# The end of the gate-and-up stage: order of the last tile's work, and the places of one quantization piece

**Profiler page.** One profiled execution on the slowest core, in us unless ns is written; L12 is line 12 of the kernel. 1 busy time (PEld: TensorE's weight loads), 2 busy tenths in 40 slices (PEclk: granted clock), 3 DMA queues, 4 the chain that ended last, 5 costly groups with the idle time before them and its releaser, 6 DMA issues.

```text
span 1784.6 us, 28165 instructions
## 1 busy us (share of the span) xinstructions
PE 1757.0 (98%) x8192; PEld 1466.5 (82%) x8192; DVE 1505.5 (84%) x2964; ACT 649.4 (36%) x815; POOL 155.7 (9%) x292
## 2 busy tenths in 40 slices
PE   6999999999999999999999999999999999999999
PEld 5788888888888888888888888888888888888887
DVE  5888988988898888987998888987999898896554
ACT  4433334324433334324433344324433343222321
POOL 5000000110000000010000001011001001000000
PEclk9899999999999999999999999999999999999999
DMA  7655543554655544554555545454554445445553
GB/s 215 196 168 179 169 133 127 182 171 131 192 179 171 156 147 145 168 166 149 181 175 172 162 128 171 154 166 145 159 154 143 141 134 175 154 144 193 188 188 101
DMA packets 161520, 288.87 MB, mean 162 GB/s; under 512 B 17938, under 2 KB 99490, under 8 KB 161074
## 3 DMA queue, kind: packets, MB, share of 16 engines
q1 hardware_dynamic: 149010, 256.96, 44.3%
q0 software_dynamic: 12448, 31.33, 7.4%
HBM read 266.91 MB, written 44.11 MB: 174 GB/s over the span
## 4 chain that ended last, share of the span: by engine, by line
PE 90%; DVE 5%; DMA 2%; issue 1%; ACT 1%; SPq 1%; DVEq 0%; ACTq 0%
PE gate_ps L1110 8%; PE gate_ps L1111 8%; PE gate_ps L1112 8%; PE up_ps L1112 8%; PE up_ps L1110 8%; PE up_ps L1111 8%; PE t_wide L1110 6%; PE t_wide L1112 6%; PE out_ps L1110 6%; PE t_wide L1111 6%; PE out_ps L1112 6%; PE out_ps L1111 6%; PE gate_ps L1140 2%; PE up_ps L1140 2%; PE t_wide L1225 1%
## 5 line engine op out<-in xcount | busy, mean ns | idle before, releaser
L559 ACT ACTIVATE w_hi<-w_raw 128x1024 fp32r<-128x1024 f32 x320 | 342.0, 1069 | 840.2 <-PE up_ps L1112 243.1
L757 DVE TENSOR_TENSOR w_lo<-w_raw,w_hi 128x1024 fp32r<-128x1024 f32 x300 | 366.8, 1223 | 133.5 <-ACT w_hi L559 130.0
L870 DVE COPY_PREDICATED room<-q_mask,code_ps 128x256 f32<-128x256 uint8 (+1 forms) x840 | 362.4, 480 | 2.9
L1110 PE MATMUL gate_ps<-x_both,w_hi 128*128 128x512 f32 (+1 forms) x712 | 282.9, 397 | 8.7 <-DVE x_both L764 8.7
L1112 PE MATMUL gate_ps<-x_both,w_lo 128*128 128x512 f32 (+1 forms) x712 | 279.4, 392 | 0.0
L1111 PE MATMUL gate_ps<-x_both,w_hi 128*128 128x512 f32 (+1 forms) x712 | 279.2, 392 | 0.0
L864 DVE TENSOR_SCALAR q_mask<-room,thr 128x256 uint8<-128x256 f32 (+1 forms) x840 | 273.2, 366 | 0.7
L1110 PE MATMUL up_ps<-x_both,w_hi 128*128 128x512 f32 x672 | 262.7, 391 | 0.2 <-DVE w_lo L757 0.2
L1111 PE MATMUL up_ps<-x_both,w_hi 128*128 128x512 f32 x672 | 262.4, 390 | 0.0
L1112 PE MATMUL up_ps<-x_both,w_lo 128*128 128x512 f32 x672 | 262.4, 390 | 0.0
L1110 PEld LDWEIGHTS gate_ps<-x_both,w_hi 128*128 128x128 f32 x712 | 135.4, 190 | 35.2 <-DVE x_both L764 9.0
(11 more groups left out here) (163 smaller groups left out, 2398.3 us busy)
## 6 DMA issues: line engine op xcount, KB each, us to landing
w_raw<-w_in SPq DMA_DIRECT2D x268, 512.0 KB, 3.8
b_raw<-bgu_gathered SPq DMA_DIRECT2D x261, 128.0 KB, 2.5
w_raw<-weff_scratch SPq DMA_DIRECT2D x32, 512.0 KB, 4.1
bgu_gathered<-bgu_in SPq DMA_DIRECT2D x32, 352.0 KB
x_scratch<-x POOLq DMA_DIRECT2D x32, 256.0 KB, 4.0
out<-x SPq DMA_DIRECT2D x31, 256.0 KB, 2.3
ad_gathered<-ad_in SPq DMA_DIRECT2D x32, 192.0 KB
w_raw<-ad_gathered SPq DMA_DIRECT2D x12, 512.0 KB, 3.5
```

What stands on the lines that cost most here:

```text
L559: return nc.scalar.activation(dst, src, ACT.Copy)
L757: done = nc.vector.tensor_tensor(by_tile(w_lo, c % SLOTS), raw_by_tile(c, last), f32(by_tile(w_hi, c % SLOTS)), ALU.subtract)
L870: add(lambda: nc.vector.copy_predicated(target, q_mask[:, 2 * (i % 3) + chain, 0:width], code_of.to_broadcast([P, width])), after=0, befor ...
L1110: mm(out_ap, w_hi_ap, m_hi, start=start, stop=False)
```

**Old kernel.**

| | us |
|---|---|
| median of 3 runs | 1788.02 (1784.97 to 1788.17) |
| profiled execution, its own time | 1786.19 |
| its span in the profile | 1784.6 |
| TensorE (PE) busy in the span | 1757.0 (98%) |
| VectorE (DVE) busy | 1505.5 (84%) |
| ScalarE (ACT) busy | 649.4 (36%) |
| PE's idle time until b_stack is split, whole execution | 7.0, in 8 waits, longest 3.9 |
| of it at the end of F, in each of the 4 groups | 0.4 |

**Reference program.**

```
gate = x @ W_gate.T + adapter(x, A_gate, B_gate)     # x: 2048 x 1024, F = 2752
up   = x @ W_up.T   + adapter(x, A_up, B_up)
act  = silu(gate) * up
x    = x + act @ W_down.T + adapter(act, A_down, B_down)
w_eff = quantize(weight + delta) * scale + delta     # 1024 x 1024, delta = 2 * lora_B @ lora_A
x    = x + x @ w_eff.T
```

**Change tried.** In the last pair of places of the fifth piece (`at` is 4, `k` is 7) ScalarE rounds the last B tile and does Silu before it rounds the last A_down unit; VectorE splits that B tile and forms the product before it splits the unit. VectorE's 71 quantization steps of the fifth piece are dealt to places 0 to 5, about 12 to a place, where they were dealt to places 0 to 7, about 9 to a place. The other four pieces of F, and all instructions themselves, stay.

```diff
 # ScalarE
                 def pairs(i, at):
                     for k in range(8):
+                        late = at and k == 7
                         act.wait_ge(unit_done, base + i * 8 + (5 + k))
-                        round_unit(8 + at * 8 + k, half + (i - at) * 4)
+                        if not late:
+                            round_unit(8 + at * 8 + k, half + (i - at) * 4)
                         if k % 2 == 1:
                             q = i * 4 + (1 + k // 2)
                             paired(q)
-                            silu_pair(g * FT + q, 1 + k // 2)
-                            round_b(g * LN_B + q + 1, 2 * P)
+                            if late:
+                                round_b(g * LN_B + q + 1, 2 * P)
+                                silu_pair(g * FT + q, 1 + k // 2)
+                                round_unit(8 + at * 8 + k, half + (i - at) * 4)
+                            else:
+                                silu_pair(g * FT + q, 1 + k // 2)
+                                round_b(g * LN_B + q + 1, 2 * P)
                             round_act(g * FT + q, 1 + k // 2, act_hi[:, bass.ds(q, 1), :])
 # VectorE
                 def pairs(i, at):
                     steps = piece_steps(g * NPIECE + i, 256)
                     for k in range(8):
-                        split_unit(8 + at * 8 + k, base + i * 8 + (8 + k))
+                        late = at and k == 7
+                        if not late:
+                            split_unit(8 + at * 8 + k, base + i * 8 + (8 + k))
                         if k % 2 == 1:
                             q = i * 4 + (1 + k // 2)
-                            product(g * FT + q, 1 + k // 2)
-                            split_b(g * LN_B + q + 1, 2 * P)
+                            if late:
+                                split_b(g * LN_B + q + 1, 2 * P)
+                                product(g * FT + q, 1 + k // 2)
+                                split_unit(8 + at * 8 + k, base + i * 8 + (8 + k))
+                            else:
+                                product(g * FT + q, 1 + k // 2)
+                                split_b(g * LN_B + q + 1, 2 * P)
                             split_act(g * FT + q, 1 + k // 2, bass.ds(q, 1))
-                        share(steps, k, 8)
+                        if not at:
+                            share(steps, k, 8)
+                        elif k < 6:
+                            share(steps, k, 6)
```

**Forecast.** The prediction took TensorE, busy 98% of the span, to bound the kernel; removing 0.58 us of wait and about 0.1 us of restart in four groups, 2.4 to 2.8 us together, gave 1785.2 us, from 1782.4 to 1787.6.

**After the run.** New time over old: 0.9986, so close to no change.

With the change the kernel takes 1785.76 us (median of 20 runs, 1783.35 to 1787.12) where the kernel before takes 1787.82 us (20 runs, 1784.97 to 1790.57): a ratio of 0.9986 with a 95% interval of 0.9980 to 0.9993, or 2.5 us (1.3 to 3.6). (The ratio is an estimate from all runs; the medians themselves lie 2.1 us apart.) The span of the profiled execution went from 1784.6 to 1781.9 us.

A forecast was written before the change was run, and what follows sets the result against it.

The forecast's parts named there:

- TensorE bounds the kernel and waits there for one thing: End of F: TensorE, busy 98% of the span, stands still only for the split of the last B tile.
- The sum: 0.58 us of gap by starts and about 0.1 us of slower restart a group, 2.4 to 2.8 us in all: End of F, four groups: the whole wait goes, 0.58 us and about 0.1 us restart each, 2.4 to 2.8 us together.
- ScalarE rounds B 2.7 us sooner: End of F, second group: ScalarE rounds B at 678.33 instead of 681.05, so rounded B is there near 679.4.
- VectorE, crowded in six places, ends the split at 682.6, 1.6 us before TensorE wants it: Second group: VectorE leaves place 5 some 3 us late, at 679, splits other A_down unit until 681.4, B until 682.6.
- About 7 us of room: End of F: the A_down unit split later still has some 7 us before its products.
- It ends slower if the crowded places make VectorE late: End of F: B split ending after 685.4 us, wait growing 0.6 us a group, gives about 1790 us; slower has 0.06.
- What VectorE no longer does after 685 us makes stage D's preparations earlier, where TensorE doesn't wait: After F's end: VectorE, relieved of steps after 685, prepares stage D earlier, where TensorE doesn't wait; no size given.

**Why the prediction was right.**

The main cause, shown: at the end of stage F TensorE stood still for the split of the last B tile, in each of the four groups, and the new order on ScalarE and VectorE took that wait away: VectorE splits that tile ahead of the last A_down unit and of the product, where it did so behind both. From the last gate product to stage D's first product it was 11.6 us a group before and is 10.92 us after, 2.7 us less in four groups; the timed runs gave 2.5 us less (1.3 to 3.6). The forecast was 1785.2 us, from 1782.4 to 1787.6, and most likely within 0.2% of the time before; 1785.76 us were measured, 0.14% less by the ratio.

- *TensorE bounds the kernel and waits there for one thing.* Right. The wait for the B split is gone and no other wait took its place: TensorE's next products, of A_down and of stage D, started without one.
- *The sum: 0.58 us of gap by starts and about 0.1 us of slower restart a group, 2.4 to 2.8 us in all.* Right: 0.65 to 0.69 us a group. The sum itself is a little high: 0.58 us four times is 2.3, with the restart 2.7, so the terms give 2.3 to 2.7 us. The traces bear the restart out: from the first B product to the first A_down product it is 0.95 us behind the wait and 0.85 without one. The bracket in the timeline said 0.42 us; the lost time is read from the starts. The Trainium skill, in "Perfetto Trace Analysis", section "Tensor Engine Instruction (MATMUL, LD_WEIGHTS)", says that the end of a product in a profile is estimated and not seen; the trace agrees, as a record of 0.39 us stands at every 0.23 us, so that an idle time counted from such an end comes out short.
- *ScalarE rounds B 2.7 us sooner.* Too much: in the second group it began at 678.70 us instead of 681.05, 4.95 us ahead of the last gate product's start instead of 2.97, so 2.0 us sooner. It can't begin when the A_down unit did, since b_stack has one buffer and the products of the tile before must have read it; the trace names them as what it waited for. It didn't matter, because VectorE came to the split later still, at 681.83 us.
- *VectorE, crowded in six places, ends the split at 682.6, 1.6 us before TensorE wants it.* Right in kind, with less room: it left the last quantization step at 679.61 us (679 was said), ended the other A_down unit's split at 681.79 (681.4) and the B split at 683.05, and TensorE took it up at 683.88. The room was 0.8 us. (The last A_down unit, split after it, was ready at 685.90 us; its products come 32 products of 0.23 us after 684.73, near 692. About 7 us of room were said, 6.2 were there.)
- *It ends slower if the crowded places make VectorE late.* They cost room but not time. With the quantization moved and the old order kept, TensorE waited 1.0 to 2.3 us a group and the kernel took 1796.5 us instead of 1788.75 (ratio 1.0041, 1.0028 to 1.0055). So this half of the change is a cost that the other half covers.
- *What VectorE no longer does after 685 us makes stage D's preparations earlier, where TensorE doesn't wait.* Right. With the new order alone, and the quantization in its eight places, the kernel gained the same: ratio 0.9987 (0.9978 to 0.9996) beside 0.9986 (0.9980 to 0.9993) for both, with no wait at the end of F either. With both parts the split of stage D's first unit ended at 688.2 us of the second group instead of 690.7, and TensorE began D only at 694.6, so coming earlier bought nothing there. With the new order alone the B split was ready 2.15 us before TensorE took it up, more than with both parts.

That the time hangs on this wait was also shown by making it longer: with nine quantization steps ahead of the B split the waits grew to 4.4 to 4.6 us and the kernel to 1815.3 us (ratio 1.0154, 1.0138 to 1.0169). By the traces, the stretch from the last gate product to stage D's first product changed, over four groups, by -2.7 us with the whole change, -2.7 with the order alone, +8.9 with the quantization alone and +25.3 with the longer wait; the timed runs gave -2.5, -2.3, +7.3 and +27.5 us.

What is left open: whether the moved quantization is worth anything at all. Its gain or loss beside the new order is smaller than these runs resolve. In one profile each, TensorE's waits for B splits at the starts of the second to fourth group came to 0.9 us with both parts, 1.9 with the order alone and 1.4 before; with the quantization alone they came to 1.4 as well, so that the moved quantization shortens them is not shown. Nor was the new order tried on one engine at a time. The rows before name VectorE's as the one that mattered: in the second group ScalarE had rounded B at 682.12 us and VectorE took it up at 683.56. VectorE was free of the steps ahead of the A_down unit at 680.86 (the row below), so by an estimate from these rows, VectorE's new order alone would have ended the split near 683.3, about 0.9 us before TensorE wanted it.

```profile
680.42 0.44 DVE L870 COPY_PREDICATED room<-q_mask,code_ps 128x256 f32<-128x256 uint8 x1
```

**What to carry to other kernels.**

When an engine that is busy 98% of the time has one short repeated wait, follow the engine that releases it back through its own fixed order: what must be ready first goes first, and work with microseconds of room (here the A_down unit, split 6 us before its products) goes behind it. Moving other work out of the way too may cost more than it gives, since it makes the same engine late somewhere earlier; try the two halves apart. Size the gain by the distance of starts, group by group, and expect the whole gain only if no other wait stands right behind the first.

**What the runs showed of the hardware.**

A wait of TensorE can cost more than its length. After waits of 4.4 to 4.6 us the granted clock was at 0.50 (1.2 GHz) behind every one of the four, and 512-column products started 0.43 us apart instead of 0.23; that cost 1.7 us in two groups and 2.9 us in the other two, restart included (the stretch from the last gate product to stage D less the gap and less the 10.92 us that it takes without a wait). After waits of about 2 us it fell once in three: 2.06 us was followed by half speed and 3.2 us lost, 2.04 and 2.25 us were not; why is open. After one wait of 0.98 us and four of 0.4 us at this place it did not fall. The Trainium skill, in "TensorE: Matmul & The Clock Gate", section "Back-to-back issue gap", gives the gap of isolated products of N columns as N / 1.2 ns at the low clock and N / 2.4 + 2.5 ns at the high one, by which 512 columns would be 427 and 216 ns, estimates from that page; the trace agrees at the low clock with 0.43 us and lies a little over it at the high one with 0.23 us. The lower spacing that the section gives for a stream of products with weight loads is not seen in these traces; they show 0.23 us.
